# Variance roots moved from GpSimd to VectorE, h kept at its block's parity, and twelve unread matmuls before the second chain

**Profile.** How to read it: one execution, slowest core, us unless ns; L and a number is a source line. 1 busy time by engine, 2 the same in 40 slices (tenths; PEclk the granted TensorE clock), 3 DMA queues, 4 the chain that set the end, 5 groups by cost and what they waited for, 6 DMA issues and landing times.

```text
span 1148.6 us, 23421 instructions
## 1 busy us (share of the span) xinstructions
PE 1086.0 (95%) x9548; PEld 752.0 (65%) x9548; DVE 937.9 (82%) x2294; ACT 731.0 (64%) x1407; POOL 30.6 (3%) x31
## 2 busy tenths in 40 slices
PE   1596999999999999999999999999999999999997
PEld 1255889988776655554444444555566677899996
DVE  8687889898888887886886868787887877888886
ACT  2274678877766665655555556555666777788664
POOL 4000100000000000000000000000000000000011
PEclk9698999999999999999999999999999999999998
DMA  9994223222211312113012020203031022111132
GB/s 366 410 406 143 61 80 87 84 74 93 102 50 62 120 58 94 37 67 138 8 62 108 30 103 31 97 29 115 1 106 69 29 87 79 58 67 58 44 96 56
DMA packets 30202, 110.94 MB, mean 97 GB/s; under 512 B 4240, under 2 KB 7440, under 8 KB 29072
## 3 DMA queue, kind: packets, MB, share of 16 engines
q1 hardware_dynamic: 27504, 105.69, 25.1%
q0 software_dynamic: 2592, 3.77, 2.0%
HBM read 70.06 MB, written 35.62 MB: 92 GB/s over the span
## 4 chain that ended last, share of the span: by engine, by line
PE 77%; DVE 15%; ACT 3%; DMA 3%; issue 2%; SPq 0%; POOL 0%; DVEq 0%; ACTq 0%
PE gate L917 33%; PE gate L903 24%; PE gate L921 9%; PE gate L923 8%; DVE stats L402 3%; DVE fio L528 2%; DVE h_hi L541 2%; DVE x_lo L502 2%; DVE cell_g L530 2%; ACT cell_g L694 1%; PE gate L846 1%; DVE h_out L551 1%; DVE h_lo L557 1%; DMA stage<-in_x 1%; DVE x_norm L497 1%
## 5 line engine op out<-in xcount | busy, mean ns | idle before, releaser
L917 PE MATMUL gate<-h_hi,w_t 128*128 128x384 f16 (+60 forms) x4032 | 548.9, 275 | 5.8 <-DVE h_hi L543 2.3
L681 ACT ACTIVATE fio<-gate,bias,down 128x392 f32<-128x392 f32 (+59 forms) x510 | 305.7, 633 | 231.9 <-PE gate L923 229.5
L917 PEld LDWEIGHTS gate<-h_hi,w_t 128*128 128x128 f16 x4032 | 322.3, 98 | 144.6 <-DVE h_hi L543 5.1
L903 PE MATMUL gate<-x_hi,w_t 128*128 128x8 f16 (+54 forms) x2032 | 357.8, 274 | 0.0
L903 PE MATMUL gate<-x_lo,w_t 128*128 128x8 f16 (+54 forms) x1016 | 267.6, 274 | 0.0
L528 DVE TENSOR_TENSOR fio<-fio,cell_g 128x752 f32<-128x752 f32 (+61 forms) x254 | 176.0, 693 | 107.7 <-ACT cell_g L681 95.7
L921 PE MATMUL gate<-h_lo,w_t 128*128 128x384 f16 (+60 forms) x1008 | 243.5, 275 | 7.2 <-DVE h_lo L557 4.6
L923 PE MATMUL gate<-h_lo,w_t 128*128 128x384 f16 (+60 forms) x1008 | 243.1, 275 | 0.0
L903 PEld LDWEIGHTS gate<-x_hi,w_t 128*128 128x128 f16 x2032 | 177.0, 98 | 70.5 <-issue 3.6
L541 DVE TENSOR_TENSOR h_hi<-fio,cell_g 128x376 f16<-128x376 f32 (+61 forms) x254 | 108.7, 428 | 71.0 <-ACT cell_g L694 65.5
L694 ACT ACTIVATE cell_g<-cell_g 128x376 f32<-128x376 f32 (+61 forms) x254 | 105.6, 416 | 85.7 <-DVE cell_g L530 84.6
(11 more groups left out here) (73 smaller groups left out, 457.8 us busy)
## 6 DMA issues: line engine op xcount, KB each, us to landing
stage<-in_x SPq DMA_DIRECT2D x48, 512.0 KB, 12.4
x_raw<-in_x SPq DMA_DIRECT2D x16, 512.0 KB, 14.9
x_raw<-in_x_diag SPq DMA_DIRECT2D x4, 1024.0 KB, 4.9
out_diag<-x_raw SPq DMA_DIRECT2D x4, 1024.0 KB, 4.2
x_raw<-in_x_diag SPq DMA_DIRECT2D x4, 960.0 KB, 4.6
out_diag<-x_raw SPq DMA_DIRECT2D x4, 960.0 KB, 3.7
x_raw<-in_x_diag SPq DMA_DIRECT2D x4, 896.0 KB, 4.6
out_diag<-x_raw SPq DMA_DIRECT2D x4, 896.0 KB, 4.1
```

What stands on the lines that cost most here:

```text
L681: last = nc.scalar.activation(out, banks[c][g][:, 0:n], func, bias=bias[:, g:g + 1], scale=down[:, 0:1])
L903: last = nc.tensor.matmul(out[g][:, 0:m], w_t[:, l, g, IS, :], moving, start=not small(t) and number == 0, stop=t == 0 and number == 2, sk ...
L917: nc.tensor.matmul(out[g], w_t[:, l, g, part, :], h_hi[:, c, a + shift:a + shift + n], start=False, stop=False, skip_group_check=True)
```

**Old kernel.**

| what | value |
|---|---|
| time, median of 3 (lowest to highest) | 1150.59 us (1150.0 to 1150.78) |
| profiled execution | 1150.43 us, its span 1148.6 us |
| TensorE matmuls busy | 1086.0 us (95%) |
| VectorE busy | 937.9 us (82%) |
| ScalarE busy | 731.0 us (64%) |
| GpSimd busy | 30.6 us (3%) |
| TensorE on the chain that ended last | 77% |
| VectorE on that chain | 15% |

**Computes.**

```python
def _gn(v, G=32, eps=1e-5):                 # 32 groups of 4 channels, per image
    m, s = mean(g), var(g)
    return (g - m) / sqrt(s + eps)
xs  = skew(_gn(x))                          # row i shifted right by i: 64 + 63 = 127 columns
i_s = einsum('oi,bihw->bohw', w_is, xs) + b_is
def step((h, c), ist):
    gates = ist + w_ss[:, :, 0] @ shift_down(h) + w_ss[:, :, 1] @ h + b_ss
    o, f, ig = sigmoid(gates[:3C]); g = tanh(gates[3C:])
    c = f * c + ig * g
    h = o * tanh(c)
out = x + unskew(hs)
```

**Modification.** The roots of the variances are taken on VectorE alone: a first value from the bits of the variance (an integer multiply and add), then three Newton steps in place of one. The subtraction of the mean from block 0 comes right after the first value, ahead of the roots. For chain 1 the root's instructions are interleaved with the h of unit 10. GpSimd's power, its buffer and its semaphore go. TensorE issues twelve 512-column float16 matmuls, whose sums nobody reads, after the second group-sum matmul of chain 1 and before its wait for the scales. Every block keeps its h in slot k % 2, and the first step of a block waits only for the DMA add of block k - 2.

```diff
+WARM = 12
-            return h_out[:, c, 0, 0:n]
+            return h_out[:, c, k % 2, 0:n]
...
+            def first_root(c):
+                variance, root, _ = root_parts(c)
+                link(nc.vector.tensor_scalar(root.bitcast(I32), variance.bitcast(I32), -0.5, float(0x5F3759DF),
+                                             ALU.mult, ALU.add))
+            def root_error(c):
+                variance, root, error = root_parts(c)
+                link(nc.vector.scalar_tensor_tensor(error, root, -0.5, root, ALU.mult, ALU.mult))
+                link(nc.vector.tensor_tensor(error, error, variance, ALU.mult))
+            def better_root(c):
+                _, root, error = root_parts(c)
+                link(nc.vector.scalar_tensor_tensor(root, error, 1.5, root, ALU.add, ALU.mult))
             def group_scales(c):
-                dve.wait_ge(s_rstd, c + 1)
-                link(nc.vector.scalar_tensor_tensor(temp, power, -0.5, power, ALU.mult, ALU.mult))
-                link(nc.vector.tensor_tensor(temp, temp, variance, ALU.mult))
-                nc.vector.scalar_tensor_tensor(scale, temp, 1.5, power, ALU.add, ALU.mult).then_inc(s_scale, 1)
+                root_error(c)
+                nc.vector.scalar_tensor_tensor(rstd[:, c * B:(c + 1) * B], error, 1.5, root, ALU.add,
+                                               ALU.mult).then_inc(s_scale, 1)
...
                 if i == 0:
-                    for j in (k - 2, k - 1):
-                        if j >= 0 and by_dma(j) and (j % 2 == k % 2 or not by_dma(k)):
-                            dve.wait_ge(s_added[c][j % ADD_SIGNALS], 16 * dma_adds_to(j))
+                    if k >= 2 and by_dma(k - 2):
+                        dve.wait_ge(s_added[c][(k - 2) % ADD_SIGNALS], 16 * dma_adds_to(k - 2))
...
             def first_block(c):
-                normalise_first(c, 0, 0, 0, B)
...
             late_chunks(VECTOR_CHUNKS[0])
+            first_root(0)
+            normalise_first(0, 0, 0, 0, B)
+            root_error(0)
+            better_root(0)
+            root_error(0)
+            better_root(0)
             group_scales(0)
             first_block(0)
...
                 if u + 1 == LEAD:
                     group_variances(1)
-                h_and_background(u, c, t)
+                    first_root(1)
+                    normalise_first(1, 0, 0, 0, B)
+                    root_error(1)
+                    h_high(u, c, t)
+                    better_root(1)
+                    h_low(u, c, t)
+                    root_error(1)
+                    better_root(1)
+                    group_scales(1)
+                    first_block(1)
+                else:
+                    h_and_background(u, c, t)
-                if u + 1 == LEAD:
-                    group_scales(1)
-                    first_block(1)
...
         def _(pool):
-            def start(c):
-                own = slice(c * B, (c + 1) * B)
-                pool.wait_ge(s_var, c + 1)
-                nc.gpsimd.tensor_tensor(dev[:, 2, own], dev[:, 1, own], half[:, 0:B], ALU.pow).then_inc(s_rstd, 1)
...
             def group_sums(c, chunks):
...
+                if c == 1:
+                    for _ in range(WARM):
+                        nc.tensor.matmul(banks[1][0][:], ident[:], w_t[:, 0].rearrange("p g s i -> p (g s i)")[:, 0:512],
+                                         start=True, stop=True)
                 pe.wait_ge(s_scale, c + 1)
```

More of the change, by code:

```diff
@@ L215, in diagonal_lstm_program @@
         stats = sb("stats", [P, 2, CHUNKS, 6], F32)
-        half = sb("half", [P, B], F32)
         early_sigmoid = sb("early_sigmoid", [P, 1], F32)
@@ L256, in diagonal_lstm_program @@
         s_var = sem("variance_ready")
-        s_rstd = sem("rstd_ready")
         s_scale = sem("group_scale_ready")
@@ L422, in group_variances, with root_parts @@
                                         ALU.add).then_inc(s_var, 1)
-            def group_scales(c):
-                own = slice(c * B, (c + 1) * B)
-                variance, power, temp, scale = dev[:, 1, own], dev[:, 2, own], dev[:, 3, own], rstd[:, own]
-                dve.wait_ge(s_rstd, c + 1)
-                link(nc.vector.scalar_tensor_tensor(temp, power, -0.5, power, ALU.mult, ALU.mult))
-                link(nc.vector.tensor_tensor(temp, temp, variance, ALU.mult))
-                nc.vector.scalar_tensor_tensor(scale, temp, 1.5, power, ALU.add, ALU.mult).then_inc(s_scale, 1)
+                dve.wait_ge(s_var, c + 1)
+            def root_parts(c):
+                own = slice(c * B, (c + 1) * B)
+                return dev[:, 1, own], dev[:, 2, own], dev[:, 3, own]
+            def first_root(c):
[9 more added lines that the diff above has]
+                link(nc.vector.scalar_tensor_tensor(root, error, 1.5, root, ALU.add, ALU.mult))
+            def group_scales(c):
+                _, root, error = root_parts(c)
+                root_error(c)
+                nc.vector.scalar_tensor_tensor(rstd[:, c * B:(c + 1) * B], error, 1.5, root, ALU.add,
+                                               ALU.mult).then_inc(s_scale, 1)
                 dve.wait_ge(s_scale, c + 1)
@@ L627, in _ @@
                     late_chunks(1)
+                if u > 0 and UNITS[u - 1][0] == c and added[c]:
+                    dve.wait_ge(s_out[c], added[c])
                 if u + 1 == LEAD:
                     group_variances(1)
-                if u > 0 and UNITS[u - 1][0] == c and added[c]:
-                    dve.wait_ge(s_out[c], added[c])
-                h_and_background(u, c, t)
+                    first_root(1)
[10 more added lines that the diff above has]
+                    h_and_background(u, c, t)
                 if u + 1 < LEAD:
                     late_chunks(sum(VECTOR_CHUNKS[:u + 2]) - taken[0])
-                if u + 1 == LEAD:
-                    group_scales(1)
-                    first_block(1)
             add_x(*UNITS[-1])
@@ L785, in _ @@
         def _(pool):
-            def start(c):
-                own = slice(c * B, (c + 1) * B)
-                pool.wait_ge(s_var, c + 1)
-                nc.gpsimd.tensor_tensor(dev[:, 2, own], dev[:, 1, own], half[:, 0:B], ALU.pow).then_inc(s_rstd, 1)
-            nc.gpsimd.memset(half[:], -0.5)
             nc.gpsimd.memset(bias_split[:], 0.0)
@@ L806, in add_block @@
                                     accum_op=ALU.add).then_inc(s_added[c][k % ADD_SIGNALS], 16)
-            start(0)
             for u, (c, t) in enumerate(UNITS):
-                if (c, t) == (1, 0):
-                    start(1)
                 k, i = place(t)
```

**Predicted.** TensorE was taken as bound by its own work over most of the span, with time lost at three stalls. Terms 1.25 + 0.4 + 1.9 + 0.4 = 3.95 us off 1150.59 gave 1146.6 us, range 1145.0 to 1148.4.

**Effect.** Change in run time: -0.35%.

The changed kernel takes 1146.49 us (median of 6 runs, 1145.21 to 1146.96) where the kernel before took 1150.09 us in the same comparison (6 runs, 1149.80 to 1150.78): 3.60 us less, a ratio of 0.9965 with a 95% interval of 0.9952 to 0.9978. 1146.6 us was forecast.

What follows compares the result with a forecast made beforehand.

Steps and rivals of the forecast that it cites:

- The wait in the last block: Last block: h waits 1.91 us for block 30's add, chain and step are serial, so all 1.9 us go.
- The roots for chain 1: Start of chain 1: VectorE alone takes about 3.35 us, so L486 starts near 102.5 instead of 103.76, gaining 1.25 us.
- The wait near 145 us: Wait for an add at 145 us, idling VectorE 1.31 and TensorE 0.73 us; counted as 0.4 us gained.
- The clock: 100 to 108 us: twelve matmuls hold 2.4 GHz; up to 1.6 us at stake, 0.4 us counted.
- The feared way to a slower kernel: Chain 1's start: slow matmuls hold TensorE past the scales, shifted units lose more than the tail gives; 1151.5 us, slower 0.02.

**Why the prediction was right, and where two of its terms were not.**

The main cause of the gain is the slot of h, not the roots: with each block's h kept in the slot of its parity, so that VectorE no longer waits for a DMA add of the block just before, and nothing else changed, the kernel took 1147.00 us against 1149.84, 2.84 us less, where the whole change won 3.60. In the traces the two waits that it takes away are worth 1.40 and 2.00 us. The whole change without its twelve unread matmuls took 1145.39 us beside these runs, so the roots on VectorE add 1.6 us; in the traces it is 1.54. The unread matmuls take 0.7 us back.

The forecast was 3.95 us off, from four terms; 3.60 us came. That the total fits is luck: one term was 1 us too small, and another had the wrong sign. The places of the traces add up to 4.70 us in one trace of the change and 3.75 in another, where the medians give 3.60 and 3.73. They are measured from one run of the kernel before, and how long its waits are differs from run to run.

**The wait in the last block, put at 1.9 us: right, 2.00 us in the traces.** VectorE's h waited 1.91 us there for the DMA add of an earlier block, on a chain where each step waits for the last, and no other wait took its place. With the slot and the wait of the last block changed alone the kernel took 1148.06 us, 1.78 us less than before, and its trace won 2.00 us at that block, of which it lost 0.47 in the last unit.

**The roots for chain 1, put at 1.25 us: right in mechanism, a little small, 1.54 to 1.60 us.** The step that was mis-sized is the length of VectorE's new row of instructions, put at about 3.35 us. From the variance to the multiply by the root it took 3.02 us, because instructions that don't wait for the one before them (among the h of unit 10 and the subtraction of the mean) start as little as 0.09 us after it, while the linked ones start 0.2 us apart. GpSimd's power had been late for a reason that the forecast doesn't name: the variance was there at 99.30 us, but GpSimd first issued a DMA add, at 100.28, and took up the power at 100.84. Whether taking the power ahead of that issue would have won as much was not tried. (TensorE's idle time of 5.72 us ends with the first products at 104.76 us, so it began at 99.04 and not with the variance at 99.14.) The forecast had nothing for chain 0, and nothing was seen that would tell otherwise: how far a kernel is ahead of the kernel before at unit 10, ahead of chain 1's start, is 0.11 to 1.20 us in seven traces, and 0.34 and 0.73 in the two of these that keep GpSimd's power.

**The wait near 145 us, put at 0.4 us: mis-sized, 1.4 us.** VectorE idled 1.31 us there, waiting for a DMA add, and TensorE only 0.73; the forecast took about half of the smaller figure, without a reason given. TensorE is the bottleneck of the kernel on the whole, but it isn't on the path here. In the trace of the kernel before, the chain of work that ended last, followed back, runs from the end of this add over VectorE and ScalarE alone until 152 us. Three of its pieces, with start and length:
```profile
140.00 5.09 DMA x_raw<-h_out
...
145.18 0.34 DVE h_out L551
...
146.29 0.56 ACT x_hi L647
```
Busy shares would not have told: from the cell's sum of unit 28 to that of unit 31, the same work in both, TensorE was busy 7.35 of 8.58 us before and 6.95 of 7.18 after, VectorE 6.70 and 6.62, so that TensorE is the busier of the two in both. VectorE's instructions run in the order of the program in every trace, so its wait holds up the h of one chain and the cell of the other, and normalising as well. Three traces in which this wait was 0.77, 1.31 and 1.83 us long differ by just as much in what follows, 0.53 us ahead and 0.52 behind: on this path a microsecond of VectorE's wait is a microsecond of the kernel.

**The clock, put at a gain of 0.4 us: wrong, a loss of 0.2 to 1.2 us.** The forecast had the unread matmuls hold 2.4 GHz through the start of chain 1. They did in two of three traces. But the high clock was worth next to nothing there: without the matmuls, at 1.2 GHz from 101 to 107 us, VectorE waited 0.29 us for the next gates, and one unit later the kernel was only 0.06 us behind the one with them, because two VectorE instructions of 1.35 us each, and ScalarE's cast of the same columns behind them, set the pace. And a stretch at 1.2 GHz came afterwards, at 111 to 115 us, or 109 to 117, in all three traces with the matmuls and in none of the five without them. There TensorE works without a break, so it costs: 0.29 us in one trace, 1.25 and 1.26 in two others. With the change as it is and without its matmuls on the same chip the times were 1145.96 us (1145.80 to 1146.26) and 1145.25 us (1144.69 to 1145.98). That the matmuls bring the late stretch about is shown by these runs; how they do is not. With them TensorE idled 2.2 us in one piece behind its early products, and without them 0.8 us. The Trainium skill says in "TensorE: Matmul & The Clock Gate", under "What's actually happening", that "the default state is throttled, and activity releases the throttle"; the traces agree, in that the late stretch comes behind one where TensorE had little to do (1.77 of 4.00 us busy from 108 to 112 us in one trace). The same page, under "Why this matters for your kernels", advises leaving no long idle gaps between bursts of matmuls. Filling the long gap did not keep the clock up here: the late stretch came although no idle gap between the unread matmuls and it was longer than 2.2 us.

The feared way to a slower kernel, matmuls at half clock that hold TensorE past the scales, came about in part: in one trace the clock fell under them and they took 4.04 us in place of 2.75. They still ended 0.23 us before the first products were ready, and cost nothing by that.

**What to carry to other kernels.**

A wait on an engine is priced by the stage it stands in: where that engine is on the chain of work there, all of it counts, whatever the kernel's main bottleneck is, and the chain tells this, not the busy shares. Waits on a DMA's completion that come from reuse of one buffer can be cheap to remove; here the second slot was there already. Matmuls issued only to hold TensorE's clock should be tried with and without on the same chip, and the granted clock read in the stretches behind them too: what they hold where another engine sets the pace may be paid back where TensorE does.

**What the runs showed that I had not expected.**

TensorE's granted clock fell during an unbroken row of matmuls: in the trace with roots and matmuls alone it went from 1.00 to 0.50 at 99 us, with TensorE busy 1.00 of 1.00 us on both sides of the fall, after a slack stretch (0.39 of 1.00 us busy from 96 to 97). In the other two traces with these matmuls the clock held 1.00 through all twelve. What decides between the two was not tried.

The DMA add that ends the first wait took 4.55, 5.09 and 5.61 us from issue to landing in three kernels that issue it alike, and the waits of 0.77, 1.31 and 1.83 us differ by just that. So a part of the scatter of the kernel before, 1148.67 to 1151.08 us over 26 runs, can come from such waits; how much was not measured.
